# Gathers of a DLRM top network: first-pass marks, an earlier round start, and fewer waits on TensorE

## The chip, the cores and the metric

The kernel runs on one core of a Trainium2 chip. Its metric is the device time of one execution in microseconds (us), taken as the median of several runs. The engines are named as the profile names them: PE is TensorE, ACT is ScalarE, DVE is VectorE, POOL is GpSimd, SP is SyncE.

## What is computed

A batch of 2048 samples has one dense vector of 128 numbers and 26 table indices each. Each index picks a row of 128 numbers from its table. The dense vector and the 26 rows form 27 vectors per sample. Their pairwise dot products feed three layers:

```python
e = jnp.stack([tbl_0[ids[:, 0]], ..., tbl_25[ids[:, 25]]], axis=1)
combined = jnp.concatenate([dense_output[:, None, :], e], axis=1)
interactions = jnp.einsum('bfd,bgd->bfg', combined, combined)
interactions_flat = interactions[:, iu, ju]          # the 351 pairs above the diagonal
z = jnp.concatenate([dense_output, interactions_flat], axis=1)
h = jnp.concatenate([z, r_dense_output], axis=1)
h = jnp.maximum(h @ W_top1 + b_top1, 0.0)
h = jnp.maximum(h @ W_top2 + b_top2, 0.0)
y = h @ W_top3
```

## The kernel before, in words

The batch is worked in 8 rounds (`STEPS`) of 256 samples, two tiles of 128 each. Round 0 is called the first pass here. It also loads the tables and the weights. PE's program is one loop over all 8 rounds; the other engines write round 0 out by hand and loop from round 1.

Tables come in two kinds. Ten small tables (`ONEHOT_TABLES`, 1000 or 1250 rows) stay in SBUF, split into a high and a low part (`hi`, `lo`). Looking one up is called a unit, 0 to 9. DVE compares the ids with row numbers and writes a one-hot matrix in two halves (`make_onehot`, L478). PE multiplies it with `hi` and `lo` (`unit`, L622): 16 products for a 1000-row table, 20 for the last. ACT copies the result into `emb_t` (`take_onehot`, L342). Each half that PE finishes raises the semaphore `onehot_used`. DVE needs it to reuse one of four one-hot buffers, and ACT to copy. Each copy raises `onehot_moved`, which PE needs two units later.

Sixteen tables are gathered. POOL issues one indirect DMA per table and tile (`gather`, L286): 128 rows of 512 bytes. A call of `gather(i, g)` issues four of them, for tile `i` and group `g`, so a round has 8 groups and 32 gathers. PE transposes them (`transposes`, L632) and ACT moves them to `emb_t` (`take_slots`, L358).

At the end of a round PE forms the Gram products, 512 small matmuls in four quarters of 128 (`gram_products`, L651). Each quarter raises `gram_ready`, and ACT copies it out (`take_gram`, L363). The pairs of a round are transposed and multiplied with the weights during the next two rounds (`turn`, `turn_pairs`, `first`, `second`).

PE's order in a round is: unit 0, transposes (0,0) and (0,1), unit 1, transposes (0,2) and (0,3), unit 2, turns 0 and 1, unit 3, turns 2 and 3, unit 4, `second`, unit 5, `turn_pairs`, units 6 and 7, transposes (1,0) and (1,1), unit 8, transposes (1,2) and (1,3), `first(0)`, unit 9, `first(1)`, the Gram. The parts of earlier rounds are left out in the first pass.

POOL runs ahead: in round b it gathers tile 1 of round b and then tile 0 of round b+1. From round 1 each group waits for a mark, a point in PE's work (`released`, L300). Tile 1: group 0 waits for the whole Gram of the round before (`gram_ready`, b * 4), group 1 for unit 1, group 2 for turn 1 (`turned`), group 3 for unit 4. Tile 0 of the next round: group 0 waits for unit 5, group 1 for unit 7, group 2 for the last transposes, group 3 for unit 9. The first pass (L291 to L298 and L316 to L320) has no such marks: tile 1's groups wait for ids and for space that two tables leave (`lo_made`), and tile 0's for transposes that are long past. The semaphore `gather_begun` is raised at a mark and nobody waits for it.

PE gives several semaphores a head start (`AHEAD`) at its beginning (L608 to L613), so that waits "two behind" pass at first. The helper functions wait like this:

```python
def unit(b, u):
    pe.wait_ge(onehot_moved, b * ONE + (u - 1 + AHEAD))
def transposes(b, i, g):
    pe.wait_ge(gathered[i][g], b * (16 * GROUP) + 16 * GROUP)
    n = i * NG + g
    pe.wait_ge(slots_moved, b * (2 * NG) + (n - 1 + AHEAD))
```

## Time and profile before

| what | value |
|---|---|
| median of 3 runs | 520.14 us (517.35 to 526.39) |
| the profiled execution's own time | 508.29 us |
| its span, first to last instruction | 506.5 us |
| mean granted TensorE clock | 0.881 of full speed |

The profiled execution is one run, and it is 11.85 us shorter than the median of the others. Times inside it are read from the span's start. "Idle before" is the time in which an engine did nothing ahead of an instruction, and the name behind the arrow is what the profile holds to have ended it. "remote" or "another core or an unknown queue" means that the profile found no local event that fits. "issue" means that the engine waited for nothing that the profile shows.

### The profile page before, as it was taken

To read this page: it belongs to the slowest core of one execution; us is meant where nothing else is said; L and a number is where in the kernel's file an instruction comes from. 1 tells how busy PE (TensorE), PEld (TensorE's weight loads), DVE (VectorE), ACT (ScalarE), POOL (GpSimd) and SP (SyncE) were. 2 spreads that over 40 slices of the span, in tenths; PEclk is the share of its full clock that TensorE was granted. 3 is DMA by queue.
4 is the path that set the end of the run, shared out by engine and by line. 5 is a ranking of instruction groups with operands and counts; after the bars stand their busy time and mean duration, and the time that the engine had idled before them with its cause. 6 is when DMAs were issued, how large, how long until landed. Compare 5 with 4: busy or idle time off the path is not lost.

```text
span 506.5 us, 15251 instructions
## 1 busy us (share of the span) xinstructions
PE 377.9 (75%) x6472; PEld 355.9 (70%) x6472; DVE 246.4 (49%) x307; ACT 146.3 (29%) x302; POOL 251.7 (50%) x264
## 2 busy tenths in 40 slices
PE   1345664886878877967969595959869496879986
PEld 1235654875878876966969594959769495879986
DVE  3663744464255644347246474237346292356432
ACT  2341222421234131332223231331224141332430
POOL 5867670455536655366536565255525556362000
PEclk9978595789899879999789799888979799797999
DMA  8993331022222222122212232122212222110000
GB/s 208 249 287 111 98 96 39 19 68 84 63 52 63 62 77 58 41 84 62 63 52 63 62 80 53 43 63 72 74 52 58 62 57 63 31 47 26 0 1 1
DMA packets 20606, 36.04 MB, mean 71 GB/s; under 512 B 7698, under 2 KB 9490, under 8 KB 20596
## 3 DMA queue, kind: packets, MB, share of 16 engines
q1 hardware_dynamic: 12260, 18.84, 13.6%
q0 software_dynamic: 8192, 16.79, 12.8%
q10 hardware_dynamic: 144, 0.26, 0.2%
q8 instruction: 7, 0.11, 0.1%
q14 instruction: 3, 0.02, 0.0%
HBM read 35.87 MB, written 0.01 MB: 71 GB/s over the span
## 4 chain that ended last, share of the span: by engine, by line
PE 58%; another core or an unknown queue 15%; issue 12%; ACT 4%; DMA 4%; DVE 3%; POOL 2%; SPq 1%; DVEq 0%; ACTq 0%
PE oh_ps L622 25%; PE work_ps L651 11%; PE work_ps L698 9%; PE work_ps L712 7%; PE tr_ps L632 4%; DMA emb_t<-table 2%; DVE onehot L478 2%; POOL emb L286 2%; DMA emb<-table,ids_sb 1%; ACT emb_t L342 1%; PE work_ps L663 1%; ACT emb_t L358 1%; SPq L227 1%; ACT pairs L371 1%
## 5 line engine op out<-in xcount | busy, mean ns | idle before, releaser
L286 POOL DMA_INDIRECT emb<-table,ids_sb x256 | 250.8, 980 | 211.4 <-issue 90.2
L478 DVE TENSOR_TENSOR onehot<-ids_b,rows_ps 125x1024 fp32r<-125x1024 int32 (+1 forms) x160 | 191.2, 1240 | 85.3 <-PE oh_ps L622 50.6
L622 PE MATMUL oh_ps<-onehot,hi 125*128 125x256 f32 x656 | 181.5, 309 | 33.6 <-ACT emb_t L342 12.2
L622 PE MATMUL oh_ps<-onehot,lo 125*128 125x256 f32 x656 | 174.0, 297 | 4.5 <-issue 4.4
L622 PEld LDWEIGHTS oh_ps<-onehot,hi 125*128 125x128 f32 x656 | 135.2, 206 | 37.6 <-issue 20.1
L622 PEld LDWEIGHTS oh_ps<-onehot,lo 125*128 125x128 f32 x656 | 135.4, 206 | 7.4 <-issue 7.4
L342 ACT ACTIVATE emb_t<-oh_ps 128x256 f32<-128x256 f32 x80 | 50.5, 639 | 183.1 <-PE oh_ps L622 98.2
L651 PE MATMUL work_ps<-emb_t 128*32 128x26 f32 x4096 | 53.9, 213 | 28.2 <-issue 25.4
L651 PEld LDWEIGHTS work_ps<-emb_t 128*32 128x32 f32 x4096 | 50.4, 133 | 32.5 <-issue 32.3
L712 PE MATMUL work_ps<-w_hi,top_in 128*128 128x256 f32 x128 | 33.5, 350 | 29.1 <-ACT pairs L371 18.5
L632 PE MATMUL tr_ps<-ident,emb 128*128 128x128 f32 x256 | 38.8, 290 | 21.3 <-DMA emb<-table,ids_sb 14.1
L712 PEld LDWEIGHTS work_ps<-w_hi,top_in 128*128 128x128 f32 x128 | 27.0, 250 | 31.5 <-issue 29.8
L632 PEld LDWEIGHTS tr_ps<-ident,emb 128*128 128x128 f32 x256 | 31.4, 150 | 25.0 <-issue 20.9
L518 DVE SCALAR_TENSOR_TENSOR top_in<-work_ps,top_in 128x512 fp32r<-128x512 f32 x16 | 11.0, 688 | 72.0 <-ACT top_in L385 72.0
L358 ACT ACTIVATE emb_t<-tr_ps 128x512 f32<-128x512 f32 x64 | 44.0, 752 | 5.7 <-PE tr_ps L632 4.1
L698 PE MATMUL work_ps<-top_in,w_hi 128*128 128x256 f32 x192 | 39.6, 284 | 5.4 <-issue 5.1
L698 PEld LDWEIGHTS work_ps<-top_in,w_hi 128*128 128x128 f32 x192 | 31.6, 190 | 6.1 <-issue 5.7
L363 ACT ACTIVATE gram<-work_ps 128x416 f32<-128x416 f32 x32 | 16.6, 518 | 61.7 <-PE work_ps L651 61.7
L502 DVE COPY pairs<-work_ps 128x40 f32<-128x40 f32 (+4 forms) x40 | 6.6, 216 | 47.5 <-remote 37.7
L698 PE MATMUL work_ps<-top_in,w_lo 128*128 128x256 f32 x96 | 27.2, 283 | 1.1 <-issue 1.1
L385 ACT ACTIVATE top_in<-work_ps 128x512 fp32r<-128x512 f32 x16 | 9.6, 600 | 60.3 <-PE work_ps L698 60.2
L712 PE MATMUL work_ps<-w_lo,top_in 128*128 128x256 f32 x64 | 21.8, 340 | 0.0
(49 smaller groups left out, 211.3 us busy)
## 6 DMA issues: line engine op xcount, KB each, us to landing
ids_b<-ids_t SPq DMA_DIRECT2D x39, 256.0 KB
emb<-table,ids_sb POOLq DMA_INDIRECT x256
emb_t<-table SPq DMA_DIRECT2D x7, 448.0 KB
dense_sb<-dense_t SPq DMA_DIRECT2D x8, 128.0 KB
emb<-table SPq DMA_DIRECT2D x2, 448.0 KB
gram<-w SPq DMA_DIRECT2D x1, 768.0 KB
pairs<-table SPq DMA_DIRECT2D x1, 560.0 KB
pairs<-w SPq DMA_DIRECT2D x1, 512.0 KB
```

The lines of the kernel that those rows point to most:

```text
L286: pool.indirect_dma_start(emb[:, i, s, :], None, tables[t], bass.IndirectOffsetOnAxis(ap=ids_sb[:, i, t:t + 1], axis=0),).then_inc(gathere ...
L342: act.activation(emb_t[:, :, :, FIRST_ONEHOT + u], oh_ps[u % 2][:, 0, :].rearrange("d (t p) -> d t p", t=2), ACT.Copy)\
L358: act.activation(emb_t[:, i, :, 1 + GROUP * g:1 + GROUP * (g + 1)], tr_ps[g % 2][:, :, :].rearrange("d f p -> d p f"), ACT.Copy).then_inc( ...
L363: act.activation(gram[:, :, i, u * HALF_QUADS:(u + 1) * HALF_QUADS], work_ps[GRAM_BANK[i][u]].rearrange("r (q g) -> r g q", g=SPAN)[:, 0:S ...
L385: act.activation(h1_parts(f)[0], work_ps[H1_BANK[f]].rearrange("p (a n) -> p a n", a=2), ACT.Relu)\
L478: dve.tensor_tensor(onehot[:, n % ONEHOT_BUFFERS, 0:h, :], ids_b[0:CHUNK_ROWS, u, :].unsqueeze(1).to_broadcast([CHUNK_ROWS, h, PAIR]), row ...
L518: dve.scalar_tensor_tensor(lo_part, work_ps[H1_BANK[f]].rearrange("p (a n) -> p a n", a=2), 0.0, hi_part.bitcast(f32), ALU.max, ALU.subtra ...
L622: mm = pe.matmul(oh_ps[u % 2][:, 0, :], part[:, CHUNK_BASE[u] + chunk, :], onehot[:, (HALVES * u + s) % ONEHOT_BUFFERS, c, :], start=chunk ...
L632: t = pe.transpose(tr_ps[g % 2][:, k, :], emb[:, i, s, :], ident[:, :])
L651: mm = pe.matmul(work_ps[GRAM_BANK[i][u]][j * SPAN:(j + 1) * SPAN, q * SPAN:q * SPAN + SIDE], emb_t[:, i, sample, :], emb_t[:, i, sample, ...
L698: mm = pe.matmul(h1_out(n), w1_sb[w][:, k, n * P:(n + 1) * P], dense_in[:, x, :] if k == 3 else pairs_in[x][:, k, :], start=(k, n, w, x) = ...
L712: mm = pe.matmul(work_ps[H2_BANK][:, t * H2:(t + 1) * H2], h1_in[x][k][:, t * P:(t + 1) * P], w2_sb[w][:, k, :], start=k == 0 and (w, x) = ...
```

## The change

Three things are done. First, the first pass's gathers of tile 1 and of the next tile 0 wait for units of the first pass (2, 3, 5, 6, then 7, 8, the last transposes, 9). Second, from round 1 the first group waits for three quarters of the Gram in place of four (`b * 4 - 1`). Third, PE loses waits: `onehot_moved` for units 0 and 1, `slots_moved` for groups 0 and 1, and three of the four ahead of the Gram. The head starts are given by ACT and DVE at their beginning, and no longer by PE.

```diff
--- before.py
+++ after.py
@@ -288,34 +288,40 @@
                         bass.IndirectOffsetOnAxis(ap=ids_sb[:, i, t:t + 1], axis=0),
                     ).then_inc(gathered[i][g], 16)
 
-            for i in range(2):
-                pool.wait_ge(ids_ready[i], 16)
-                for g in range(NG):
-                    if i == 1 and g % 2 == 0:
-
-                        pool.wait_ge(lo_made, IN_EMB_T + g // 2 + 1)
-                        pool.sem_inc(gather_begun, 1)
-                    gather(i, g)
+            def after_unit(b, u):
+                pool.wait_ge(onehot_used, b * UNIT_HALVES + HALVES * (u + 1))
 
             def released(b, g, i):
 
                 if (i, g) == (1, 0):
-                    pool.wait_ge(gram_ready, b * 4)
+                    pool.wait_ge(gram_ready, b * 4 - 1)
                     pool.wait_ge(ids_ready[1], b * 16 + 16)
                 elif (i, g) == (1, 2):
                     pool.wait_ge(turned, b * NT + (2 - NT))
                 elif (i, g) == (0, 2):
                     pool.wait_ge(transposed, b * (2 * NG) + 2 * NG)
                 else:
-                    unit = {(1, 1): 1, (1, 3): 4, (0, 0): 5, (0, 1): 7, (0, 3): 9}[i, g]
-                    pool.wait_ge(onehot_used, b * UNIT_HALVES + HALVES * (unit + 1))
+                    after_unit(b, {(1, 1): 1, (1, 3): 4, (0, 0): 5, (0, 1): 7, (0, 3): 9}[i, g])
                 if (i, g) == (0, 0):
                     pool.wait_ge(ids_ready[0], b * 16 + 32)
                 pool.sem_inc(gather_begun, 1)
 
+            pool.wait_ge(ids_ready[0], 16)
+            for g in range(NG):
+                gather(0, g)
+            pool.wait_ge(ids_ready[1], 16)
+            for g in range(NG):
+                if g % 2 == 0:
+                    pool.wait_ge(lo_made, IN_EMB_T + g // 2 + 1)
+                after_unit(0, (2, 3, 5, 6)[g])
+                pool.sem_inc(gather_begun, 1)
+                gather(1, g)
             pool.wait_ge(ids_ready[0], 32)
             for g in range(NG):
-                pool.wait_ge(transposed, g + 1)
+                if g == 2:
+                    pool.wait_ge(transposed, 2 * NG)
+                else:
+                    after_unit(0, {0: 7, 1: 8, 3: 9}[g])
                 pool.sem_inc(gather_begun, 1)
                 gather(0, g)
             with pool.Fori(1, LAST) as b:
@@ -330,6 +336,9 @@
 
         @block.scalar
         def _(act):
+            act.sem_inc(onehot_moved, AHEAD)
+            act.sem_inc(slots_moved, AHEAD)
+            act.sem_inc(pairs_act, AHEAD)
             act.dma_start(ids_b[:, 0:2, :], ids_t[0:1, 0:2, :].to_broadcast([P, 2, PAIR])).then_inc(ids_b_ready[0], 16)
 
             def table_hi(u):
@@ -461,6 +470,9 @@
 
         @block.vector
         def _(dve):
+            dve.sem_inc(h1_lo_made, 2 * AHEAD)
+            dve.sem_inc(pairs_lo_made, AHEAD)
+            dve.sem_inc(h2_biased, 1)
             dve.wait_ge(consts_made, len(row_i) + 1)
             for c in row_i:
                 last = dve.tensor_copy(row_f[c], row_i[c][:, :])
@@ -605,15 +617,9 @@
         def _(pe):
             pe.wait_ge(consts_made, len(row_i) + 1)
 
-            pe.sem_inc(onehot_moved, AHEAD)
-            pe.sem_inc(slots_moved, AHEAD)
-            pe.sem_inc(pairs_lo_made, AHEAD)
-            pe.sem_inc(h1_lo_made, 2 * AHEAD)
-            pe.sem_inc(pairs_act, AHEAD)
-            pe.sem_inc(h2_biased, 1)
-
             def unit(b, u):
-                pe.wait_ge(onehot_moved, b * ONE + (u - 1 + AHEAD))
+                if u > 1:
+                    pe.wait_ge(onehot_moved, b * ONE + (u - 1 + AHEAD))
                 for s in range(HALVES):
                     pe.wait_ge(onehot_ready, b * UNIT_HALVES + (HALVES * u + s + 1))
                     for c in range(HALF[u]):
@@ -627,7 +633,8 @@
             def transposes(b, i, g):
                 pe.wait_ge(gathered[i][g], b * (16 * GROUP) + 16 * GROUP)
                 n = i * NG + g
-                pe.wait_ge(slots_moved, b * (2 * NG) + (n - 1 + AHEAD))
+                if g > 1:
+                    pe.wait_ge(slots_moved, b * (2 * NG) + (n - 1 + AHEAD))
                 for k, s in enumerate(GROUPS[g]):
                     t = pe.transpose(tr_ps[g % 2][:, k, :], emb[:, i, s, :], ident[:, :])
                 t.then_inc(transposed, 1)
@@ -635,10 +642,6 @@
             def gram_products(b, i, u):
                 if (i, u) == (0, 0):
                     pe.wait_ge(onehot_moved, b * ONE + (ONE + AHEAD))
-                    pe.wait_ge(dense_put, b + 1)
-                    pe.wait_ge(slots_moved, b * (2 * NG) + (2 * NG + AHEAD))
-
-                    pe.wait_ge(pairs_lo_made, b * 2 + (AHEAD - 1))
                 if (i, u) == (0, 1):
                     pe.wait_ge(h1_lo_made, b * 2 + (2 * AHEAD - 1))
                 if (i, u) == (1, 0):
```

On POOL, in the first pass (two DMA rows are one group of four). Before, from the second set of 16 gathers on:

```order
L286 DMA emb<-table,ids_sb 128x128 [waits ids_ready1,lo_made]
L286 DMA emb<-table,ids_sb 128x128 x7
L286 DMA emb<-table,ids_sb 128x128 [waits lo_made]
L286 DMA emb<-table,ids_sb 128x128 x7
L286 DMA emb<-table,ids_sb 128x128 [waits ids_ready0,transposed]
L286 DMA emb<-table,ids_sb 128x128 x3
L286 DMA emb<-table,ids_sb 128x128 [waits transposed]
L286 DMA emb<-table,ids_sb 128x128 x3
```

Of the change, the same place:

```order
L286 DMA emb<-table,ids_sb 128x128 [waits onehot_used,ids_ready1,lo_made]
L286 DMA emb<-table,ids_sb 128x128 x3
L286 DMA emb<-table,ids_sb 128x128 [waits onehot_used]
L286 DMA emb<-table,ids_sb 128x128 x3
L286 DMA emb<-table,ids_sb 128x128 [waits lo_made,onehot_used]
L286 DMA emb<-table,ids_sb 128x128 x3
L286 DMA emb<-table,ids_sb 128x128 [waits onehot_used]
L286 DMA emb<-table,ids_sb 128x128 x3
L286 DMA emb<-table,ids_sb 128x128 [waits ids_ready0,onehot_used]
L286 DMA emb<-table,ids_sb 128x128 x3
```

The gathers keep their order and number; each group of four now has a wait for PE's `onehot_used` in front of it.

On PE, from the last product of `first` to the second quarter of the Gram. Before:

```order
L698 MATMUL work_ps<-top_in,w_hi 128x256
L750 UNCONDITIONAL_BRANCH
L637 REGISTER_ALU
L638 REGISTER_ALU [waits onehot_moved]
L639 REGISTER_ALU [waits dense_put]
L641 ISA [waits slots_moved]
L651 MATMUL work_ps<-emb_t 32x26 [waits pairs_lo_made]
L651 MATMUL work_ps<-emb_t 32x26 x63
```

Of the change:

```order
L701 MATMUL work_ps<-top_in,w_hi 128x256
L753 UNCONDITIONAL_BRANCH
L644 REGISTER_ALU
L654 MATMUL work_ps<-emb_t 32x26 [waits onehot_moved]
L654 MATMUL work_ps<-emb_t 32x26 x63
```

Three instructions that only carried waits are gone, and the first product itself now waits for `onehot_moved`.

## Rows read from the trace of the kernel before

**Rows 1.** Page, span and part 1.

```profile
span 506.5 us, 15251 instructions
...
PE 377.9 (75%) x6472; PEld 355.9 (70%) x6472; DVE 246.4 (49%) x307; ACT 146.3 (29%) x302; POOL 251.7 (50%) x264
```

**Rows 2.** Windows of the first pass, round 4, last round; busy per engine, PEclk, DMA, GB/s.

```profile
37.00:94.00 57.00, 33.27 (x663) 30.58 (x661) 24.24 (x21) 12.74 (x20) 28.29 (x28) 0.71 0.29 83
...
265.00:322.00 57.00, 45.45 (x809) 43.27 (x809) 28.47 (x36) 16.27 (x36) 30.46 (x32) 0.88 0.23 63
...
438.00:485.00 47.00, 43.16 (x841) 41.90 (x831) 24.12 (x32) 16.48 (x36) 15.12 (x16) 0.93 0.09 22
```

**Rows 3.** Page part 5, one-hot compares: count | busy, mean | idle, releaser.

```profile
L478 DVE TENSOR_TENSOR onehot<-ids_b,rows_ps 125x1024 fp32r<-125x1024 int32 (+1 forms) x160 | 191.2, 1240 | 85.3 <-PE oh_ps L622 50.6
```

**Rows 4.** Timeline of POOL, first pass: start, duration, what, [idle before <-releaser].

```profile
32.00 0.94 POOL L286 DMA_INDIRECT emb<-table,ids_sb  x1 [2.12 <-issue]
...
55.10 0.94 POOL L286 DMA_INDIRECT emb<-table,ids_sb  x1 [2.52 <-issue]
...
94.98 0.95 POOL L286 DMA_INDIRECT emb<-table,ids_sb  x1 [19.17 <-PE work_ps L651]
```

**Rows 5.** Timeline of PE, first pass: units 2 and 3, the Gram.

```profile
40.61 0.41 PE L622 MATMUL oh_ps<-onehot,lo 125*128 125x256 f32 x1
...
42.80 0.28 PE L622 MATMUL oh_ps<-onehot,lo 125*128 125x256 f32 x1
...
80.77 2.22 PE L651 MATMUL work_ps<-emb_t 128*32 128x26 f32 x147 [2.02 <-ACT emb_t L342]
84.33 1.92 PE L651 MATMUL work_ps<-emb_t 128*32 128x26 f32 x128 [1.34 <-issue]
89.02 1.92 PE L651 MATMUL work_ps<-emb_t 128*32 128x26 f32 x127 [2.77 <-issue]
92.36 1.71 PE L651 MATMUL work_ps<-emb_t 128*32 128x26 f32 x110 [1.41 <-issue]
```

**Rows 6.** Timeline of ACT, first pass: copies of units 2, 3 and 8.

```profile
44.13 0.62 ACT L342 ACTIVATE emb_t<-oh_ps 128x256 f32<-128x256 f32 x1 [4.64 <-PE oh_ps L622]
54.84 0.62 ACT L342 ACTIVATE emb_t<-oh_ps 128x256 f32<-128x256 f32 x1 [10.09 <-remote]
...
78.23 0.62 ACT L342 ACTIVATE emb_t<-oh_ps 128x256 f32<-128x256 f32 x1 [9.20 <-remote]
```

**Rows 7.** Timeline of POOL, round 4: first gather behind each of four marks.

```profile
265.67 0.95 POOL L286 DMA_INDIRECT emb<-table,ids_sb  x1 [7.31 <-PE work_ps L651]
...
272.22 0.95 POOL L286 DMA_INDIRECT emb<-table,ids_sb  x1 [1.86 <-PE oh_ps L622]
...
284.69 0.94 POOL L286 DMA_INDIRECT emb<-table,ids_sb  x1 [2.76 <-remote]
...
310.45 0.94 POOL L286 DMA_INDIRECT emb<-table,ids_sb  x1 [2.72 <-remote]
```

**Rows 8.** Timeline of ACT, end of round 3 and round 4.

```profile
263.69 0.52 ACT L363 ACTIVATE gram<-work_ps 128x416 f32<-128x416 f32 x1 [0.93 <-PE work_ps L651]
264.81 0.52 ACT L363 ACTIVATE gram<-work_ps 128x416 f32<-128x416 f32 x1 [0.60 <-PE work_ps L651]
...
271.45 0.66 ACT L342 ACTIVATE emb_t<-oh_ps 128x256 f32<-128x256 f32 x1 [2.37 <-PE oh_ps L622]
...
280.88 0.60 ACT L342 ACTIVATE emb_t<-oh_ps 128x256 f32<-128x256 f32 x1 [6.45 <-remote]
```

**Rows 9.** Timeline of PE, round 4: units 0, 1 and 4, the Gram.

```profile
265.07 0.38 PE L622 MATMUL oh_ps<-onehot,hi 125*128 125x256 f32 x1 [0.31 <-issue]
...
269.75 0.28 PE L622 MATMUL oh_ps<-onehot,lo 125*128 125x256 f32 x1
...
277.81 0.28 PE L622 MATMUL oh_ps<-onehot,lo 125*128 125x256 f32 x1
...
316.14 5.95 PE L651 MATMUL work_ps<-emb_t 128*32 128x26 f32 x464 [1.16 <-issue]
```

## The prediction

> **What bounds the kernel now.** I read the page first, then windows, then timelines of POOL, PE and ACT. No engine fills the span: PE is busy for 377.9 of 506.5 us and POOL for 251.7 [rows 1]. The windows say where PE's idle time is. Round 4, with 32 gathers, takes 57 us for 45.5 us of busy PE. The last round has 16 gathers and takes 47 us for 43.2 [rows 2]. So 16 gathers fewer go with 10 us less, although PE does almost the same work. The gathers cost something beyond POOL's own time, and the timelines show what.
>
> In the first pass PE ends unit 2 at 40.61 + 0.41 = 41.0 and unit 3 at 42.80 + 0.28 = 43.1 [rows 5]. ACT begins to copy them at 44.13 and 54.84 [rows 6]. It had nothing else to do for 4.64 and 10.09 us: it waited for work that PE had ended 3.1 and 11.8 us earlier. A third such wait, 9.20 us, ends at 78.23. These waits lie inside two unbroken streams of 16 gathers. POOL runs from 32.00 to 52.6 (55.10 less 2.52 idle) and from 55.10 to 75.8 (94.98 less 19.17) [rows 4]. Each long wait of ACT ends some 2.3 us behind the end of a stream. I call this a late signal. The trace shows that it goes with long streams, not how it arises.
>
> With marks it is milder but present. In round 4 the second stream, groups 1 and 2 of tile 1, runs from 272.22 to 281.9 (284.69 less 2.76) [rows 7]. PE ends unit 4 at 277.81 + 0.28 = 278.1 [rows 9], and ACT stands still for 6.45 us until 280.88 [rows 8]. The first stream has only four gathers, and there unit 1 ends at 269.75 + 0.28 = 270.0 [rows 9] and is seen at 271.45 [rows 8], 1.4 us late. At the end of the round the Gram is held too: its long run starts only at 316.14, after an issue gap of 1.16 us [rows 9], while the last group has been gathered from 310.45 on [rows 7].
>
> **The change part by part: the earlier round start.** Group 0 of tile 1 now waits for the third quarter of the Gram. ACT sees the third quarter at 263.69 and the fourth at 264.81 [rows 8], so the mark comes 1.12 us earlier. POOL reacts 265.67 - 264.81 = 0.86 us behind it [rows 7, 8]. The first gather moves to 264.55, and the fourth quarter ends at 264.8, so only 0.25 us of it has a gather beside it. The stream of four then ends 1.12 us earlier too. Behind it on POOL is group 1, which waits for unit 1. Unit 1 is done at 270.0 but seen at 271.45, so that mark can gain between 0 (if the lateness has nothing to do with the stream) and 1.4 us (if it goes entirely). I take it that lateness ends with the stream, as it did in the first pass. The long stream then runs about 1.1 us earlier, and so does the end of ACT's 6.45 us wait. Some of that is eaten at later marks, so I take 0.8 us a round. There are 7 such rounds: 7 x 0.8 = 5.6 us gained, bounds 0 and 7 x 1.4 = 9.8.
>
> The gathers of tile 1 are not needed until after unit 7, so their landing is not a term. Their only weight is in what they do to signals.
>
> **The first pass.** Nothing changes until the first 16 gathers are issued at about 30 us. Then tile 1's group 0 waits for unit 2 instead of starting at 32.00. Unit 2 ends at 41.0, plus POOL's reaction of 0.86: start at 41.9, so POOL begins 9.9 us later. Two things pull against each other.
>
> The gain: the streams are no longer blind. If PE's signals are late, POOL's marks are late too, and the stream stops. The waits of 10.09 and 9.20 us [rows 6] should shrink to the kind seen in round 4, 6.45 us [rows 8]: about 2 x 3.2 = 6.4 us, plus the 3.1 us by which unit 2 was seen late, since no gather now runs beside it.
>
> The loss: POOL's own length. 32 gathers at 20.6 / 16 = 1.29 us in the first stream, or 9.7 / 8 = 1.21 in round 4's, take about 32 x 1.25 = 40 us [rows 4, 7]. Without any wait POOL would end at 41.9 + 40 = 81.9. Units 3 and the last transposes are passed marks; units 5, 6, 7, 8 and 9 may each cost a wait as in round 4, 1.86 to 2.76 us [rows 7], so at most 13.8 us and at least nothing. I take half of five waits of 2.3, 5.8 us: POOL ends near 87.7, and its last group starts 5 us earlier, at 82.7. From the start of that group to the Gram's end round 4 takes 316.14 + 5.95 - 310.45 = 11.6 us [rows 7, 9]. So the first pass's Gram ends at 94.3. Before it ended at 92.36 + 1.71 = 94.1 [rows 5]. The term is +0.2 us. The low end is 76.9 + 11.6 = 88.5, which is -5.6 us. The high end, with all five waits at 2.76, is 90.7 + 11.6 = 102.3, and 13.3 instead of 11.6 where the Gram takes what it took in the first pass (80.77 to 94.07, rows 5): 104.0, +9.9 us. The middle is what both pulls come to, so I take 0.
>
> DVE could have been the next bound: 12 compares of units 4 to 9 at 1.24 us [rows 3] are 15 us, and with its other first-pass work it is through long before POOL is. The cover is therefore POOL's. Without it the first pass would gain more (rival A).
>
> The Gram of the first pass has gaps of 1.34, 2.77 and 1.41 us between its quarters with POOL idle [rows 4, 5], where every wait had long been met. In the Trainium skill, page "Runtime: NRT & Kernel Launch", section "Instruction fetch mechanics", an engine's instructions come in blocks of 256 over a DMA queue. A quarter is 128 matmuls and 128 weight loads, so the gaps fit that rule. By it the gathers that now run beside this Gram could lengthen its fetches, which speaks against the change; no row here shows a first Gram with gathers beside it. With the gaps doubled, 5.5 us, the sum below would be 508.2.
>
> **The waits on PE.** Some 10 instructions of a round's PE program go, and no time for them shows in the trace. Unit 0 of round 4 begins 0.31 us behind the Gram with its wait in place [rows 9], the loop's branch included. Every dropped wait was met already. I take 0, bounds 0 and 0.31 x 7 = 2.2 us gained. The head starts on ACT and DVE are six instructions at the start of the program, while the first tables are on their way. They cost nothing, as the first PE wait that needs them is at unit 2.
>
> **Sum.** 508.3 - 5.6 + 0 + 0 = 502.7 us for the profiled execution. It stood 11.8 us under the median of 520.14, so on the median's scale I say 514.5. A change under 2% (10.4 us) is about what a measurement of this kernel can't tell from none.
>
> **The rivals.**
> A, clearly faster: short streams free the first pass. For it: in a stream of only four gathers unit 1's signal was 1.4 us late and no more [rows 8, 9]. Then POOL ends near 81.9 and the Gram near 88.5: -5.6, the rounds give the full 7 x 1.12 = 7.8, PE's waits 2: 520.1 - 15.4 = 504.7. Against it: all five marks would have to be passed on arrival.
> B, nothing moves: the 1.12 us are given back at unit 1, whose end doesn't depend on the gathers, and POOL waits there longer. For it: PE runs units 0 to 4 of round 4 in 13.0 us, from 265.07 to 278.1 [rows 9], without a stop that a mark could cause. Then 520.
> C, the first pass is late: POOL's later start is paid in full and the Gram falls into the last stream, +9.9 us, no gain in the rounds: 530. The point from which it decides is POOL's last group of tile 0 starting behind 88 us.
> D, slower, at the Gram of every round: the first group beside the fourth quarter holds that quarter, as the last group holds the Gram's beginning in round 4. That hold lasted until 316.14 [rows 9], with the stream ending about 310.45 + 4 x 1.25 = 315.4. So the quarter would end near 264.55 + 5.0 = 269.6 instead of 264.8. That is +4.8 x 7 = 34 us: 554. It decides where a hold sets in within 0.25 us of the first gather; in round 4 unit 0, right behind the Gram and beside gathers from 265.67 on, was not held at all [rows 7, 9], so I give it little.
>
> **How the numbers follow.** Forecast 514.5: 0.45. A: 0.23. B: 0.17. C: 0.10. D: 0.05. The forecast's own spread is 509 to 521. Leaving out D and parts of A and C gives 503 to 529. Faster by over 2% means under 509.7: A and a little of the forecast, 0.25. Slower by over 2% is D and half of C, 0.10. The rest is 0.65.
>
> **What would show it.** Right: POOL's first gather of tile 1 near 41.9; no ACT wait over 7 us in the first pass; the first-pass Gram ending at 90 to 98; the rounds' first gather about 0.3 us before the Gram ends, the second group about 1 us nearer to it than the 7.4 us of round 4 (264.8 to 272.22); rounds of about 56.5 us. Wrong: the second group at the same distance (B), a Gram with a hole ahead of its fourth quarter (D), POOL's first-pass groups strung out past 95 us (C), or a first pass ended before 88 (A).

## The result and the profile after

The changed kernel takes 532.12 us (median of 10 runs, 527.38 to 541.34). The kernel before took 520.2 us (median of 10, 512.07 to 526.39). The ratio is 1.030, with a 95% interval of 1.023 to 1.038: the change makes the kernel 3% slower. Here and below a ratio and its interval compare only the fast runs of both kernels, those within 1.5% of the fastest of the same kernel, while a median takes all runs, so the two need not agree (here the medians alone give 1.023). The forecast was 514.5 us with a range of 503 to 529.

The page of the kernel after:

```profile
span 526.6 us, 15182 instructions
...
PE 391.4 (74%) x6472; PEld 366.2 (70%) x6472; DVE 244.8 (46%) x307; ACT 146.1 (28%) x302; POOL 249.1 (47%) x264
```

Against [rows 1] the span is 20.1 us longer, and the engines' work is almost the same. PE's busy time is 13.5 us more, at a lower granted clock (0.864, before 0.881); what else is in it was not followed.

Where the 20.1 us lie is best read from ACT's copies of the Gram, one per quarter. The table gives the start of the third quarter's copy in each round and the time from round to round. Round r's row is its own Gram. The last column is how far the fourth quarter's copy is behind the third's. The units behind a Gram belong to the next round.

| round | third copy, before | after | round time, before | after | difference | fourth behind third, after |
|---|---|---|---|---|---|---|
| 0 | 90.77 | 91.72 | | | +0.95 | 7.11 |
| 1 | 148.87 | 153.14 | 58.10 | 61.42 | +3.3 | 6.69 |
| 2 | 205.91 | 211.70 | 57.04 | 58.56 | +1.5 | 1.12 |
| 3 | 263.69 | 270.19 | 57.78 | 58.49 | +0.7 | 6.70 |
| 4 | 320.92 | 330.74 | 57.23 | 60.55 | +3.3 | 6.66 |
| 5 | 379.06 | 392.40 | 58.14 | 61.66 | +3.5 | 6.66 |
| 6 | 437.37 | 453.26 | 58.31 | 60.86 | +2.6 | 6.66 |
| 7 | 484.26 | 504.41 | 46.89 | 51.15 | +4.3 | 1.12 |

Of the 20.1 us, 0.95 lie ahead of the first pass's third copy and 19.2 in the seven rounds behind it. The loss comes round by round, and a round is lengthened by what happened at the Gram of the round before it. Before, the fourth copy was 1.1 to 1.2 us behind the third in every round but the first. Now it is 6.7 to 7.1 us behind in six rounds. There are two exceptions. Round 7 has no gathers behind its Gram. In round 2 POOL began its gathers 1.6 us behind its mark and not 0.86, as it also did in round 2 of the kernel before (208.65, behind a fourth copy at 207.03), and round 3, which follows it, is only 0.7 us longer. The six rounds that follow a late fourth copy are longer by 3.1 us on average.

ACT's timeline shows both kinds, round 2 and then round 4 (L372 is the copy of a quarter, L351 that of unit 0):

```profile
211.70 0.52 ACT L372 ACTIVATE gram<-work_ps 128x416 f32<-128x416 f32 x1 [0.62 <-PE work_ps L654]
212.82 0.52 ACT L372 ACTIVATE gram<-work_ps 128x416 f32<-128x416 f32 x1 [0.61 <-PE work_ps L654]
...
330.74 0.52 ACT L372 ACTIVATE gram<-work_ps 128x416 f32<-128x416 f32 x1 [0.84 <-PE work_ps L654]
337.40 0.52 ACT L372 ACTIVATE gram<-work_ps 128x416 f32<-128x416 f32 x1 [6.14 <-remote]
337.81 0.66 ACT L351 ACTIVATE emb_t<-oh_ps 128x256 f32<-128x256 f32 x1
```

POOL's timeline has the first gathers behind these two Grams, and the next group:

```profile
213.31 0.94 POOL L286 DMA_INDIRECT emb<-table,ids_sb  x1 [5.86 <-PE work_ps L654]
...
331.60 0.95 POOL L286 DMA_INDIRECT emb<-table,ids_sb  x1 [6.24 <-PE work_ps L654]
...
340.62 0.95 POOL L286 DMA_INDIRECT emb<-table,ids_sb  x1 [4.32 <-PE oh_ps L628]
```

In round 2 the first gather starts at 213.31, behind the fourth quarter (seen at 212.82), and nothing is late. In round 4 it starts at 331.60, 0.86 us behind the mark, while the fourth quarter runs. ACT then stands idle for 6.14 us ahead of that quarter's copy. The copy starts 1.1 us after the stream of four gathers has ended (340.62 - 4.32 = 336.3). Unit 0's copy starts at 337.81, so all signals given in between come together.

DVE's timeline shows who waits for them. It needs `onehot_used` of unit 0:

```profile
337.49 4.61 DVE L490 TENSOR_TENSOR onehot<-ids_b,rows_ps 125x1024 fp32r<-125x1024 int32 x4 [9.28 <-remote]
```

PE is behind the fourth quarter and goes on into unit 0, but it is held too. These are the first product of unit 0, the last four transposes before unit 1, the first product of unit 1, and the first of unit 4:

```profile
332.65 0.38 PE L628 MATMUL oh_ps<-onehot,hi 125*128 125x256 f32 x1 [0.22 <-issue]
...
337.29 0.60 PE L639 MATMUL tr_ps<-ident,emb 128*128 128x128 f32 x4 [0.83 <-issue]
337.65 0.37 PE L628 MATMUL oh_ps<-onehot,hi 125*128 125x256 f32 x1
...
348.12 0.38 PE L628 MATMUL oh_ps<-onehot,hi 125*128 125x256 f32 x1 [2.18 <-DVE onehot L490]
```

From unit 0 to unit 1 PE takes 5.0 us. Before it took 2.8 (265.07 to 267.88), also with four gathers beside it. Counted from the third quarter's copy, unit 1 begins 2.6 to 3.1 us later than before behind five of the six late copies, 4.0 us later in round 1, and 0.1 us earlier in round 3, which follows the copy in time. So PE's own loss ahead of unit 1 is about the size of the 3.1 us; what follows in a round adds to it or gives some of it back. In rounds 4, 5 and 6 unit 4 also waits 2.2 us for DVE, which had stood idle. That wait is not all due to the late signals: it shows as well in runs below whose fourth copy is in time.

Being beside gathers is not enough to make a signal late. In the kernel before, the first gather behind the Gram starts at 265.67 [rows 7] and PE ends unit 0 at 267.3. ACT copies it at once:

```profile
267.29 0.63 ACT L342 ACTIVATE emb_t<-oh_ps 128x256 f32<-128x256 f32 x1 [1.97 <-PE oh_ps L622]
```

Unit 1 ends 4.4 us into the same stream, and is seen 1.4 us late, 1.1 us behind the stream's end [rows 8]. Why the signal of the small Gram products is held and that of unit 0 is not, stays open.

### The profile page after: what moved, and what is told of

Its sections match the earlier page's. It is cut to its first block, busy times and chain, and to the rows that moved or that the text cites. A ratio compares the mean times of both kernels' runs of the same rounds, so it can differ in the third digit from the quotient of the medians.

```text
span 526.6 us, 15182 instructions
## 1 busy us (share of the span) xinstructions
PE 391.4 (74%) x6472; PEld 366.2 (70%) x6472; DVE 244.8 (46%) x307; ACT 146.1 (28%) x302; POOL 249.1 (47%) x264
## 4 chain that ended last, share of the span: by engine, by line
PE 58%; another core or an unknown queue 15%; issue 12%; DVE 7%; POOL 3%; DMA 3%; ACT 2%; DVEq 0%; ACTq 0%
PE oh_ps L628 24%; PE work_ps L701 11%; PE work_ps L654 11%; PE tr_ps L639 5%; DVE onehot L490 4%; PE work_ps L715 4%; POOL emb L286 3%; DMA emb<-table,ids_sb 2%; PE work_ps L666 2%; ACT pairs L380 1%; DVE h L537 1%; DVE h L541 1%; ACT emb_t L367 1%; PE work_ps L683 0%
## 5 line engine op out<-in xcount | busy, mean ns | idle before, releaser
L286 POOL DMA_INDIRECT emb<-table,ids_sb x256 | 248.2, 969 | 231.8 <-issue 87.5
L628 PE MATMUL oh_ps<-onehot,hi 125*128 125x256 f32 x656 | 184.7, 313 | 35.6 <-DVE onehot L490 29.8
L628 PE MATMUL oh_ps<-onehot,lo 125*128 125x256 f32 x656 | 176.8, 300 | 1.0 <-issue 0.9
L628 PEld LDWEIGHTS oh_ps<-onehot,lo 125*128 125x128 f32 x656 | 137.0, 209 | 3.8 <-issue 3.8
L351 ACT ACTIVATE emb_t<-oh_ps 128x256 f32<-128x256 f32 x80 | 50.6, 633 | 167.2 <-PE oh_ps L628 89.6
L654 PE MATMUL work_ps<-emb_t 128*32 128x26 f32 x4096 | 56.0, 210 | 36.6 <-issue 28.8
L701 PE MATMUL work_ps<-top_in,w_hi 128*128 128x256 f32 x192 | 44.7, 309 | 5.3 <-issue 5.0
L715 PE MATMUL work_ps<-w_hi,top_in 128*128 128x256 f32 x128 | 31.4, 336 | 17.9 <-ACT pairs L380 17.5
L372 ACT ACTIVATE gram<-work_ps 128x416 f32<-128x416 f32 x32 | 16.6, 518 | 90.0 <-PE work_ps L654 59.2
L701 PEld LDWEIGHTS work_ps<-top_in,w_hi 128*128 128x128 f32 x192 | 35.9, 216 | 5.8 <-issue 5.5
L715 PEld LDWEIGHTS work_ps<-w_hi,top_in 128*128 128x128 f32 x128 | 26.0, 241 | 19.2 <-issue 17.5
L701 PE MATMUL work_ps<-top_in,w_lo 128*128 128x256 f32 x96 | 30.0, 313 | 4.8 <-issue 4.8
L701 PEld LDWEIGHTS work_ps<-top_in,w_lo 128*128 128x128 f32 x96 | 20.7, 215 | 6.3 <-issue 6.3
```

What stands on the lines that cost most here:

```text
L286: pool.indirect_dma_start(emb[:, i, s, :], None, tables[t], bass.IndirectOffsetOnAxis(ap=ids_sb[:, i, t:t + 1], axis=0),).then_inc(gathere ...
L351: act.activation(emb_t[:, :, :, FIRST_ONEHOT + u], oh_ps[u % 2][:, 0, :].rearrange("d (t p) -> d t p", t=2), ACT.Copy)\
L372: act.activation(gram[:, :, i, u * HALF_QUADS:(u + 1) * HALF_QUADS], work_ps[GRAM_BANK[i][u]].rearrange("r (q g) -> r g q", g=SPAN)[:, 0:S ...
L628: mm = pe.matmul(oh_ps[u % 2][:, 0, :], part[:, CHUNK_BASE[u] + chunk, :], onehot[:, (HALVES * u + s) % ONEHOT_BUFFERS, c, :], start=chunk ...
L654: mm = pe.matmul(work_ps[GRAM_BANK[i][u]][j * SPAN:(j + 1) * SPAN, q * SPAN:q * SPAN + SIDE], emb_t[:, i, sample, :], emb_t[:, i, sample, ...
L701: mm = pe.matmul(h1_out(n), w1_sb[w][:, k, n * P:(n + 1) * P], dense_in[:, x, :] if k == 3 else pairs_in[x][:, k, :], start=(k, n, w, x) = ...
```

## The experiments

Runs of the kernel before range from 501 to 526 us over all chips. Each ratio below is therefore against runs of the kernel before on the same chip, taken alongside. The profiles give a second measure that leaves the first pass out: the time from the third copy of round 0 to that of round 7, 393.5 us before and 412.7 in the change. A table at the end of this section has it for every run. Three theories stood at the start. Q: gathers beside the Gram's fourth quarter make its signal late. F: the first pass's marks cost. W: the dropped PE waits cost.

### Whole change without the earlier round start

```diff
-                    pool.wait_ge(gram_ready, b * 4 - 1)
+                    pool.wait_ge(gram_ready, b * 4)
```

> The changed kernel with the rounds' first gathers again behind the whole Gram; first-pass marks and dropped PE waits stay. Theory Q (the gathers beside the Gram's fourth quarter make its signal late, some 2.5 us a round): most of the loss goes, 518 to 525 us, ratio to before 0.995 to 1.01, no ACT wait of 6 us ahead of the copy of the fourth quarter. Theory F (the first pass's marks put gathers into its Gram and that is what costs): it stays slow, 530 us or more, ratio 1.02 to 1.03. Theory W (PE's dropped waits): also stays at 530.

Measured: 506.79 us against 511.12, ratio 1.001 (0.991 to 1.012). The third and fourth copies of round 4:

```profile
324.50 0.52 ACT L372 ACTIVATE gram<-work_ps 128x416 f32<-128x416 f32 x1 [0.71 <-PE work_ps L654]
325.62 0.52 ACT L372 ACTIVATE gram<-work_ps 128x416 f32<-128x416 f32 x1 [0.60 <-PE work_ps L654]
```

They are 1.12 us apart again. The whole loss goes with this one line. The ratio, and not the time in us, is the test here, since this chip ran faster. F and W fall, and Q holds, though the ratio can't tell a loss or gain under 1%.

### The earlier round start alone

```diff
-                    pool.wait_ge(gram_ready, b * 4)
+                    pool.wait_ge(gram_ready, b * 4 - 1)
```

on the kernel before.

> The kernel before with only the earlier round start (third quarter). Theory Q: 7 rounds x 1.5 to 2.7 us, 530 to 539 us, ratio 1.02 to 1.035. Theories F and W: no loss here, 512 to 521 us, ratio 0.985 to 1.00.

Measured: 537.25 us against 511.12, ratio 1.049 (1.025 to 1.072).

```profile
339.70 0.52 ACT L363 ACTIVATE gram<-work_ps 128x416 f32<-128x416 f32 x1 [0.59 <-PE work_ps L651]
346.29 0.52 ACT L363 ACTIVATE gram<-work_ps 128x416 f32<-128x416 f32 x1 [6.07 <-remote]
```

The fourth copy is 6.6 us behind the third, as in the changed kernel, and again in all rounds but round 2, where the first gather started late. Q holds. The ratio lies above Q's 1.035, but its interval reaches down over it and overlaps that of the change. The seven rounds take 409.9 us, against 389.9 to 391.7 in the three other runs of this chip.

### The first pass's marks alone

The POOL part of the first pass is taken from the change, the rest is the kernel before:

```diff
+            for g in range(NG):
+                if g % 2 == 0:
+                    pool.wait_ge(lo_made, IN_EMB_T + g // 2 + 1)
+                after_unit(0, (2, 3, 5, 6)[g])
...
+                else:
+                    after_unit(0, {0: 7, 1: 8, 3: 9}[g])
```

> The kernel before with only the first pass's marks. Theory F: 530 us or more, ratio 1.02 to 1.03. Theory Q: within 5 us of before, as the first Gram ends some 5 us later or earlier, ratio 0.99 to 1.01. Theory W: ratio 1.00.

Measured: 508.62 us against 511.12, ratio 1.006 (0.997 to 1.015). No gain and no loss that can be told.

### The dropped PE waits alone

```diff
             def unit(b, u):
-                pe.wait_ge(onehot_moved, b * ONE + (u - 1 + AHEAD))
+                if u > 1:
+                    pe.wait_ge(onehot_moved, b * ONE + (u - 1 + AHEAD))
...
-                    pe.wait_ge(dense_put, b + 1)
-                    pe.wait_ge(slots_moved, b * (2 * NG) + (2 * NG + AHEAD))
-
-                    pe.wait_ge(pairs_lo_made, b * 2 + (AHEAD - 1))
```

> The kernel before with only the dropped PE waits and the head starts given by ACT and DVE. Theory W: 530 us or more. Theories Q and F: 517 to 521 us, ratio 0.995 to 1.00.

Measured: 511.33 us against 511.12, ratio 0.992 (0.971 to 1.012). Nothing that can be told from zero.

So the cause of the loss is settled to one line. What follows asks what it is about gathers beside the Gram. S is the theory that signals which PE gives after gathers have begun there are seen only when the stream ends. The runs that leave lookups out compute something else than the kernel; they serve for the question only.

### One quarter earlier still

```diff
-                    pool.wait_ge(gram_ready, b * 4)
+                    pool.wait_ge(gram_ready, b * 4 - 2)
```

> The kernel before with the rounds' first gathers behind the Gram's second quarter, one quarter earlier than in the change. Theory S (whatever PE signals after gathers have begun beside the Gram is seen only when the stream of four ends): third and fourth quarter are both copied some 1.1 us behind the stream's end, about 6 us behind the mark; as mark and stream are 1.1 us earlier than with the third quarter, the cost is not larger, ratio 1.025 to 1.05. Theory D (dose: each quarter beside gathers adds its own lateness or holds PE itself): about twice the loss of the third quarter alone, ratio 1.07 to 1.10.

Measured: 550.26 us (539.5 to 551.99, 4 runs) against 512.88; the medians stand as 1.07, with no interval. ACT's copies of the second, third and fourth quarter in round 4, then PE's products in the Gram:

```profile
344.95 0.52 ACT L363 ACTIVATE gram<-work_ps 128x416 f32<-128x416 f32 x1 [1.19 <-PE work_ps L651]
351.75 0.52 ACT L363 ACTIVATE gram<-work_ps 128x416 f32<-128x416 f32 x1 [6.28 <-PE work_ps L651]
353.47 0.52 ACT L363 ACTIVATE gram<-work_ps 128x416 f32<-128x416 f32 x1 [1.20 <-PE work_ps L651]
```

```profile
346.39 0.25 PE L651 MATMUL work_ps<-emb_t 128*32 128x26 f32 x4 [0.17 <-issue]
347.10 0.28 PE L651 MATMUL work_ps<-emb_t 128*32 128x26 f32 x6 [0.46 <-issue]
...
351.44 1.99 PE L651 MATMUL work_ps<-emb_t 128*32 128x26 f32 x130 [1.11 <-issue]
```

S said that third and fourth copy come late together. The third is 6.8 us late, at the end of the stream, but not for a late signal. At 351.44 PE has 130 products left, two more than a quarter, and the third copy starts 0.3 us later. The fourth follows at its usual distance. D said that PE itself would be held, and it is: from 346.39 on it does 4 to 6 products per 0.7 us, with a hole of 1.1 us ahead of 351.44. D holds in mechanism, and in price as far as medians can say. Round 2 shows the border. There the first gather starts at 218.57, behind the third copy at 218.05, which is in time; the fourth quarter's products are held, and its copy starts at 224.77.

So there are two forms. Where a quarter's products are still to come, PE is held. In the change PE was through with nearly all of the fourth quarter, and there the signal came late. The change's own round 0 is of the first form: the gathers start at 92.59, the fourth quarter at 93.94, and behind its first 46 products it goes on by 5 or 6 per 0.75 us.

### One gather at the third quarter, three behind the Gram

```diff
+                if (i, g) == (1, 0):
+                    gather(i, g, slice(0, 1))
+                    pool.wait_ge(gram_ready, b * 4)
+                    pool.sem_inc(gather_begun, 1)
+                    gather(i, g, slice(1, GROUP))
```

> The kernel before with one gather at the third quarter and the other three behind the whole Gram. Theory S: the stream beside the signal is one gather of 1.25 us, so the fourth quarter is seen 2 to 2.5 us behind the third instead of 6.7, and the ratio is 1.00 to 1.02. Theory T (the first gather beside the Gram trips a state that lasts for some 6 us whatever follows): the fourth quarter is copied 6 us behind the third, ratio 1.04 or more.

Measured: 520.07 us against 512.88, ratio 1.027 (1.018 to 1.035). ACT's third and fourth copy and POOL's first two gathers in round 4:

```profile
329.42 0.52 ACT L372 ACTIVATE gram<-work_ps 128x416 f32<-128x416 f32 x1 [1.09 <-PE work_ps L660]
331.81 0.52 ACT L372 ACTIVATE gram<-work_ps 128x416 f32<-128x416 f32 x1 [1.88 <-PE work_ps L660]
```

```profile
330.27 0.95 POOL L286 DMA_INDIRECT emb<-table,ids_sb  x1 [6.21 <-PE work_ps L660]
332.58 0.95 POOL L286 DMA_INDIRECT emb<-table,ids_sb  x1 [1.36 <-PE work_ps L660]
```

The fourth copy is 2.4 us behind the third, so the lateness is as long as the stream, one gather: S, and not T. The ratio is above what S gave, 1.00 to 1.02, while the medians alone give 1.014. What one gather costs is not settled: in the profile the seven rounds take 393.1 us, as in the kernel before (393.5), and the longer span lies in the first pass, which this edit leaves as it was.

### POOL busy with something else

From round 1 tile 1's group 0 is left out, and POOL writes zeros in its place:

```diff
+                if (i, g) == (1, 0):
+                    for k in range(8):
+                        pool.wait_ge(stand_in, b * 8 + (k - 7))
+                        pool.sem_inc(gather_begun, 1)
+                        pool.memset(emb[:, 1, 0:GROUP, :], 0.0).then_inc(stand_in, 1)
```

> Mark at the third quarter, but from round 1 tile 1's group 0 is not gathered: POOL writes zeros there with 8 memsets, so four of the 32 gathers of a round are left out. Theory G (the gathers' DMAs make the signals late): the fourth quarter is copied 1.1 to 1.3 us behind the third in every round; with 28 gathers fewer in all, ratio 0.95 to 0.99. Theory B (any busy POOL does it): the fourth quarter 5 us late, ratio 1.03 or more.

Measured: 508.05 us against 512.88, ratio 0.989 (0.985 to 0.994), with 28 gathers less.

```profile
325.94 0.52 ACT L374 ACTIVATE gram<-work_ps 128x416 f32<-128x416 f32 x1 [0.84 <-PE work_ps L667]
327.06 0.52 ACT L374 ACTIVATE gram<-work_ps 128x416 f32<-128x416 f32 x1 [0.60 <-PE work_ps L667]
```

```profile
326.31 0.53 POOL L323 MEMSET emb<- 128x512 f32 x1 [6.74 <-PE work_ps L667]
```

POOL begins 0.37 us after the mark's copy, well before the fourth quarter's end, and works for 5.3 us. The fourth copy is in time. A POOL busy with memsets is not the cause.

### The same bytes by SP

From round 1 the four lookups are left out, and SP copies the first 128 rows of the four tables instead:

```diff
+                sp.wait_ge(gram_ready, b * 4 - 1)
+                for s in GROUPS[0]:
+                    sp.dma_start(emb[:, 1, s, :], tables[GATHERED[s]][0:P, :]).then_inc(stand_in, 16)
```

> Mark at the third quarter, but from round 1 tile 1's group 0 is not looked up: SP copies the first 128 rows of the four tables, the same bytes into the same place, by four plain DMAs. Theory G1 (gathers issued by POOL are needed for the lateness): fourth quarter 1.1 to 1.3 us behind the third, ratio 0.95 to 0.99. Theory G2 (any DMA traffic beside the Gram does it): fourth quarter 2 us or more late, ratio 1.00 or more.

Measured: 575.33 us against 512.88, ratio 1.126 (1.119 to 1.133). ACT's third and fourth copy and SP's issues:

```profile
346.95 0.52 ACT L372 ACTIVATE gram<-work_ps 128x416 f32<-128x416 f32 x1 [0.61 <-PE work_ps L665]
348.07 0.52 ACT L372 ACTIVATE gram<-work_ps 128x416 f32<-128x416 f32 x1 [0.60 <-PE work_ps L665]
```

```profile
346.95 1.77 SPq L260 DMA_DIRECT2D emb<-table  x4
```

The four copies are issued from the moment of the third copy on, and the fourth is in time, as G1 said. The time of the run is not G1's or G2's. SP waits for the Gram in its program order, so the ids of later groups come late and POOL stood idle for 27.04 us in round 4. This run says something on the signal and nothing on the price.

### The same bytes by POOL's own plain DMAs

Again without the lookup, from round 1:

```diff
+                if (i, g) == (1, 0):
+                    for s in GROUPS[g]:
+                        pool.dma_start(emb[:, i, s, :], tables[GATHERED[s]][0:P, :]).then_inc(gathered[i][g], 16)
```

> Mark at the third quarter, but from round 1 tile 1's group 0 is not looked up: POOL copies the first 128 rows of the four tables with four plain DMAs of its own queue. Theory P (a DMA that POOL itself makes is what delays PE's signals): the fourth quarter is copied 3 to 7 us behind the third, ratio 1.02 to 1.05. Theory I (it is the indirect gather, its scattered rows): fourth quarter 1.1 to 1.3 us behind the third, ratio 0.98 to 1.00.

Measured: 517.09 us against 519.5, ratio 0.994 (0.987 to 1.000).

```profile
320.29 0.52 ACT L370 ACTIVATE gram<-work_ps 128x416 f32<-128x416 f32 x1 [0.61 <-PE work_ps L658]
321.41 0.52 ACT L370 ACTIVATE gram<-work_ps 128x416 f32<-128x416 f32 x1 [0.60 <-PE work_ps L658]
```

```profile
320.94 2.20 POOL L319 DMA_DIRECT2D emb<-table  x4 [6.67 <-PE work_ps L658]
```

P falls, I holds: four plain DMAs of POOL take 2.2 us from the mark on, and the fourth copy is 1.12 us behind the third. Of the four things put beside the fourth quarter, memsets, plain DMAs from SP, plain DMAs from POOL and indirect gathers, only the last delays PE's signal. Its rows were also scattered, which the next run doesn't part from the instruction either.

### Gathers of 16 rows

```diff
-            def gather(i, g):
+            def gather(i, g, rows=P):
...
-                        emb[:, i, s, :], None, tables[t],
-                        bass.IndirectOffsetOnAxis(ap=ids_sb[:, i, t:t + 1], axis=0),
+                        emb[0:rows, i, s, :], None, tables[t],
+                        bass.IndirectOffsetOnAxis(ap=ids_sb[0:rows, i, t:t + 1], axis=0),
```

with 16 rows for tile 1's group 0 from round 1 on, and the mark at the third quarter.

> Mark at the third quarter as in the run of that mark alone, but from round 1 tile 1's group 0 gathers only 16 of its 128 rows per table, the other rows are left out. Theory R (the rows moved make the signals late): the fourth quarter is copied 1.1 to 2.5 us behind the third, ratio 0.99 to 1.01. Theory N (the gather instruction on POOL does it, whatever it moves): still 6 us or more if a gather still takes 0.94 us of POOL, or as long as the shorter stream lasts, ratio 1.02 to 1.05.

Measured: 538.82 us against 511.94, ratio 1.053 (1.049 to 1.058).

```profile
344.56 0.52 ACT L363 ACTIVATE gram<-work_ps 128x416 f32<-128x416 f32 x1 [0.60 <-PE work_ps L651]
351.18 0.52 ACT L363 ACTIVATE gram<-work_ps 128x416 f32<-128x416 f32 x1 [6.10 <-remote]
```

```profile
345.44 0.85 POOL L286 DMA_INDIRECT emb<-table,ids_sb  x1 [5.87 <-PE work_ps L651]
...
348.90 0.84 POOL L286 DMA_INDIRECT emb<-table,ids_sb  x1 [0.30 <-issue]
```

With an eighth of the rows a gather still takes 0.85 us of POOL and the fourth copy is still 6.6 us behind the third, 1.4 us after the stream's end. N holds: it is the gather instruction, and not the amount that it moves.

### Later, or none beside the Gram

Three more places for the marks were tried on the kernel before. Tile 1's group 0 behind unit 0:

```diff
-                    pool.wait_ge(gram_ready, b * 4)
+                    pool.wait_ge(onehot_used, b * UNIT_HALVES + HALVES)
```

> The kernel before with the rounds' first gathers one step later, behind unit 0 of the new round, 2.5 us after the Gram. Theory S (only gathers beside the Gram's last products cost, the whole-Gram mark is already clear of them): no gain, the streams only begin later, ratio 1.00 to 1.02. Theory L (later is always better, since the loss grows with every step earlier): ratio 0.97 to 0.99.

Measured: 532.39 us against 519.5, ratio 1.012 (1.004 to 1.021). S was right that being further from the Gram earns nothing. L falls. The fourth copy is in time in every round, and still the seven rounds take 411.1 us in the profile, nearly as long as in the change. The first group now starts 4.5 us behind the third copy of round 4 and runs into the second, a stream of eight, beside which PE stops for up to 1.1 us at a time. Unit 4 begins 17.8 us behind that copy, 12.3 before.

Tile 0's group 3 without its mark:

```diff
-                elif (i, g) == (0, 2):
+                elif (i, g) in ((0, 2), (0, 3)):
```

> The kernel before with tile 0's group 3 following group 2 without its mark at unit 9, so that its gathers are over before the Gram begins; a stream of 12. Theory S carried on to the Gram's beginning, which is held for 4 us beside that group: the hold of the Gram goes, but the longer stream holds first and unit 9 by some 2 us more, ratio 0.98 to 1.00. Rival M (marks are worth what they cost, whatever they keep the gathers from): ratio 1.01 to 1.03.

Measured: 525.1 us (4 runs) against 519.5, medians 1.01 and no interval: unclear. PE's `first` in round 5:

```profile
383.29 0.59 PE L698 MATMUL work_ps<-top_in,w_hi 128*128 128x256 f32 x2 [1.52 <-issue]
...
387.57 0.37 PE L698 MATMUL work_ps<-dense_in,w_hi 128*128 128x256 f32 x1 [1.34 <-issue]
```

The Gram takes 6.2 us and is free, but `first(1)` ahead of it now runs in ones and twos with gaps up to 1.5 us. It takes 12.2 us (379.26 to 391.42), and 6.1 before (305.41 to 311.46). The hold has moved, and has not gone.

Tile 0's group 3 behind the whole Gram:

```diff
+                elif (i, g) == (0, 3):
+                    pool.wait_ge(gram_ready, b * 4 + 4)
```

> The kernel before with tile 0's group 3 also behind the whole Gram, together with tile 1's group 0: a stream of 8 after the Gram, none beside it. Theory S: the Gram takes 4.5 us instead of 10.6, 4 us a round are gained there, but transposes (0,3) then wait some 3 to 5 us for the late group, ratio 0.98 to 1.01. Rival M: ratio 1.01 to 1.03.

Measured: 530.34 us against 519.5, ratio 1.019 (1.011 to 1.028). PE in round 4, the Gram and then transposes (0,3):

```profile
332.53 4.66 PE L653 MATMUL work_ps<-emb_t 128*32 128x26 f32 x512
...
344.29 0.65 PE L634 MATMUL tr_ps<-ident,emb 128*128 128x128 f32 x4 [1.37 <-DMA emb<-table,ids_sb]
```

The Gram takes 4.66 us in one piece, where it was held to 10.6 before [rows 9]. The gain is given back behind it. Transposes (0,3) begin 7.1 us behind the Gram's end, some 5.5 before, with a wait for the gathers' landing. Beside the long stream PE then does unit 3 with gaps of up to 1 us, and unit 4 begins 21.4 us behind the third copy, 12.3 before. M's number, but from a hold that S didn't foresee there; the wait for the late group is the smaller part. No place tried beats the kernel before.

The table has, for each profile, the start of round 0's third copy and the time from there to round 7's. It is one execution each, so differences of a few us say nothing.

| run | round 0's third copy | seven rounds |
|---|---|---|
| kernel before | 90.8 | 393.5 |
| the change | 91.7 | 412.7 |
| change without the earlier start | 91.6 | 389.9 |
| earlier start alone | 102.8 | 409.9 |
| first pass's marks alone | 92.0 | 391.7 |
| dropped PE waits alone | 99.9 | 390.6 |
| half a Gram | 100.0 | 427.7 |
| one gather at the third quarter | 99.3 | 393.1 |
| memsets (28 gathers less) | 99.9 | 389.8 |
| copies by SP (28 less) | 78.3 | 472.8 |
| plain DMAs by POOL (28 less) | 91.6 | 392.0 |
| gathers of 16 rows | 99.0 | 412.1 |
| behind unit 0 | 100.1 | 411.1 |
| last group unmarked | 100.9 | 401.3 |
| none beside the Gram | 100.9 | 408.9 |

## Why the prediction was wrong, point by point

**Reading of the profile: right, but half.** Streams of gathers and late signals go together, and the stand-ins for the gathers show that the gather is the cause and not a companion. What the reading made little of is that PE itself is held beside them. That was in the rows, at the Gram's beginning [rows 9].

**The earlier mark: right in time, wrong in what it does.** The mark came one quarter earlier and POOL began 0.86 us behind it, at 331.60, as worked out. The failed step is the sentence that only 0.25 us of the fourth quarter has a gather beside it, and that the stream's lateness would simply end 1.1 us earlier. The overlap was small, but its length was the wrong question. What counted is whether the last product's signal is given before or after the first gather begins. Nor does lateness simply end sooner with an earlier stream: the signal was 5.5 us late, and PE was held with it. I took 0.8 us gained a round; the profile shows 3.1 lost in a round that follows a late copy. The sum gave 502.7 us for a profiled execution, and it took 528.41. Rival D was close to this mechanism, at 0.05. Its argument against itself, that unit 0 beside gathers was not held in round 4, took one dense place for another.

**D's price was off as well.** D held the quarter's products until 269.6, 4.8 us a round. That is what half a Gram beside gathers did, and the change in round 0. In the other rounds the signal was late, while PE went on into unit 0 and lost 2.6 to 3.1 us ahead of unit 1 in most rounds. With what came behind it, a round was 3.1 us longer.

**The second group's mark: wrong.** It should have come nearer to the Gram. POOL began it at 340.62, 9 us behind the first gather; before it was 6.6 [rows 7]. PE reached unit 1 late, at 337.65. Unit 1's own signal was in time: its copy starts at 339.85, and PE ends the unit at 339.8.

**The first pass: near in the profile, by luck.** I took 0. In the profile the third quarter comes 0.95 us later, and the marks alone gave 1.006 (0.997 to 1.015; the medians give 0.995). The picture of it was wrong. POOL's and ACT's rows:

```profile
38.45 0.94 POOL L286 DMA_INDIRECT emb<-table,ids_sb  x1 [11.69 <-PE oh_ps L628]
...
74.14 0.95 POOL L286 DMA_INDIRECT emb<-table,ids_sb  x1 [4.13 <-remote]
```

```profile
60.67 0.61 ACT L351 ACTIVATE emb_t<-oh_ps 128x256 f32<-128x256 f32 x1 [6.41 <-remote]
69.17 0.72 ACT L367 ACTIVATE emb_t<-tr_ps 128x512 f32<-128x512 f32 x1 [7.89 <-remote]
```

POOL ran without a pause from 38.45 to 70.0 (74.14 less 4.13): the marks for units 3, 5, 6, 7 and 8 had been passed on arrival, so they broke nothing. Of the two marks that I had called passed, the last transposes cost the 4.13 us (that one group waits for `transposed`, and not for `onehot_used` like the others). POOL was through at 83.8, near rival A's 81.9. ACT still has a wait of 7.89 us, over the 7 I had set. The time that short streams should have given back was not there.

The first Gram now lies beside gathers:

```profile
74.61 1.12 PE L654 MATMUL work_ps<-emb_t 128*32 128x26 f32 x49 [7.60 <-ACT emb_t L351]
...
78.36 0.27 PE L654 MATMUL work_ps<-emb_t 128*32 128x26 f32 x2 [1.13 <-issue]
79.82 0.33 PE L654 MATMUL work_ps<-emb_t 128*32 128x26 f32 x4 [1.18 <-issue]
...
84.85 0.34 PE L654 MATMUL work_ps<-emb_t 128*32 128x26 f32 x4 [1.20 <-issue]
85.58 3.00 PE L654 MATMUL work_ps<-emb_t 128*32 128x26 f32 x206 [0.40 <-issue]
```

It began 6.2 us earlier than before (80.77) and lost that again. It runs in spurts of 2 to 4 products with gaps of 1.1 us until the stream ends, and then goes on. A block of 256 instructions, as the Trainium skill has it ("Runtime: NRT & Kernel Launch", section "Instruction fetch mechanics"), would give gaps only every 128 products. So that rule can't account for these gaps. Of the three gaps between quarters two can still be seen, ahead of the third and the fourth. They are 1.49 and 1.94 us, where they were 2.77 and 1.41, so together they did not grow. And in the page of the change the queues for instructions moved 10 packets in the whole execution (the same before), too few for a hold in every round:

```profile
q8 instruction: 7, 0.11, 0.1%
q14 instruction: 3, 0.02, 0.0%
```

The profile of the kernel before was also a lucky one to start from. Ten of the profiles have its first pass up to the third quarter (one of them without the dropped PE waits). That quarter's copy starts at 90.8 and 91.6 us in two of them and at 99.0 to 102.8 in the other eight. In the first two POOL paused between its streams for 2.52 and 5.26 us, at 55 to 57 us. In the others no pause behind 34 us was longer than 1.33, and ACT stood still for up to 24.11 us, this in the run behind unit 0:

```profile
76.52 0.61 ACT L342 ACTIVATE emb_t<-oh_ps 128x256 f32<-128x256 f32 x1 [24.11 <-remote]
```

That may be the 11.85 us by which the profile stood under the median. All three runs with the new marks have 91.6 to 92.0. So the marks may well spare what most executions lose there, but the times of the runs don't show a gain. How much gathers weigh in the first pass shows in the run with copies by SP: POOL had no gathers from 52.5 to 84.2 us, and the third copy started at 78.3.

**PE's waits: right.** 0 was taken, and 0.992 (0.971 to 1.012) measured.

What stays open is how an indirect gather delays PE's signals and holds PE, why unit 0 of the kernel before escapes it, and what a single gather costs.

## What to carry to other kernels

A mark placed "a little earlier" isn't a small change when what it starts is an indirect gather: ask which signal of PE is given next, and who waits for it. Here the best place found for the gathers was just behind the Gram's last signal. An overlap of a fraction of a us cost 3%, and starting later did not help either, because the streams then joined. Where several edits come together, take the one whose rival has a cliff (0.25 us to spare) and run it alone first. And where one profile is 12 us off the median, look for what differs before building on it.

## What the runs showed of the hardware

- Indirect gathers on POOL (0.94 us each, one per 1.25 us) that begin while PE runs the last of its small Gram products delay what others see of PE's signals. The fourth quarter's copy came 6.6 to 6.7 us behind the third for four gathers in round 4, 2.4 us for one, and 1.1 us for none.
- The delay ends 1.0 to 1.4 us behind the last of four gathers, and 0.6 us behind a single one.
- It is not so for all of PE's work: beside the same four gathers, the signal of unit 0 in the kernel before was seen at once (267.29).
- Memsets on POOL, four plain DMAs of 64 KB from POOL, and four from SP, all beside the same quarter, left it at 1.1 us in round 4. Gathers of 16 rows instead of 128 left it at 6.6.
- Where more of the Gram lies beside the stream, PE itself slows, to 4 to 6 products per 0.7 us with half a Gram to go, until the stream ends. Longer streams hold other work too: `first(1)` took 12.2 us in place of 6.1 beside a stream of 12.
